# ScalarE instead of GpSimd writes the negated values of each recurrence step, with new written-out orders on all four engines

## The chip, the cores and the metric

One core of one Trainium2 chip runs the whole program. The metric is the device time of one execution in microseconds (us). Engines are named as in the profile: PE is TensorE (PEld its weight loads), DVE is VectorE, ACT is ScalarE, POOL is GpSimd, SP is the engine that issues most DMAs here.

## The reference, cut to what matters

The program is two transformer-like layers on 32 images with text (165 tokens of 256 channels each). The change touches only the third phase, the delta-rule attention and the feed-forward part behind it:

```
# _L1_attn_ref, per batch row b and head h (16 heads, D = 16)
def step(S, inp):
    q_t, k_t, v_t, beta_t = inp
    retrieval = einsum('bhij,bhj->bhi', S, k_t)
    S = S + einsum('bhi,bhj->bhij', beta_t * (v_t - retrieval), k_t)
    o_t = einsum('bhij,bhj->bhi', S, q_t)
    return (S, o_t)
# then x + scan_out @ w_out + b_out, and _L1_ffn_ref: softmax over 8 experts,
# the top expert's product, weighted by its probability
```

The 165 steps are sequential: each needs the state that the one before it left.

## The kernel before, in words

**Layout.** The third phase (`phase_delta`, from line 1451) holds the state as 128 partitions (4 groups of heads times 32 batch rows) by 1024 elements (4 heads of 16x16). Tokens are worked in chunks of 12 steps: 14 chunks, the last with 9 steps. `schedule` (line 1577) runs one `period` per chunk; in each, every engine runs a fixed list of stages in the order in which its own `body` writes them out. The first six periods and the last four are written out, the eight between run as four rounds of a loop with two periods each.

**Five chunks at once.** In the period of chunk `c`, the recurrence runs on `c`; `n2` is two chunks ahead (loads and statistics of its rows), `n1` one ahead (normalisation, the q/k/v/beta product, keys and betas), `p` one behind (output product, residual, statistics, router logits) and `r` two behind (router, expert weights, expert products, output rows).

**The recurrence.** Per step t, DVE runs `retrieve(c, t)`: it multiplies state by key into `mk[t % 2]` (line 2242), reduces 17 columns per row to `rk` (line 2244, 16 products and a 17th that holds the negated value, so that the sum is retrieval minus value), multiplies by beta (`u`, line 2246) and forms the outer product (line 2247). `update(c, t)` then subtracts it from the state (line 2254). The reduction waits for `s_vin`, which `value(c, t)` counts up when the 17th column is written. `value` in turn waits for `s_rk` to reach t-1 within the chunk, so it may run only after the reduction of step t-2, whose buffer it writes.

POOL runs, per step, `times_q` (line 1729: state times query, waits for the new state) and `halves` (line 1741: adds the two halves for PE, which sums the rest in `reduce`). `update(c, t)` on DVE waits until `times_q(c, t-1)` is over, because it overwrites what that reads. POOL also runs `value` (line 1720), `add_base` (1751), `beta_sum` (1757), and `rstd1` and `rstd3` (from 1682 and 1701), short chains that end in the coefficients of the two normalisations.

**Who waits for whom around the change.** ACT evacuates PE's results and scales rows. `exps(r)` needs DVE's `router_a`, and `router_b` on DVE needs `exps`. `router_b` gives the weights that `weigh_tile(r, 0)` on ACT needs. `stats3(p)` on DVE needs `add_base(p)`; `rstd3(p)` needs `stats3(p)`; `norm_d(p)` on ACT and `turn_d(p)` on PE follow. `keys_end(n1)` on DVE needs `key_inverse`; the first `retrieve` of a chunk also needs `betas` (ACT, line 2046). `norm_row(n1, 0)` needs `rstd1`, and from it the chain runs over `turn_norm`, `project` and `projected`.

Of the kernel before, what the change touches and what calls it, by code (L numbers as in the profile page):

```python
# [12 lines left out]
ALU = mybir.AluOpType  # L13
ACT = mybir.ActivationFunctionType
# [1428 lines left out]
CH = 12  # L1443
# [4 lines left out]
HD = HH * DH  # L1448


def phase_delta(nc, A, s_turn, acc_rows, proj_rows, o_rows, out):
# [5 lines left out]
    with ctx:  # L1457
# [208 lines left out]
        def _(pool):  # L1666
# [55 lines left out]
            @stage  # L1722
# [36 lines left out]
            def body(n2, n1, c, p, r):  # L1759
                times_q(c, 0)  # L1760
                value(c, 2)
                halves(c, 0)
                times_q(c, 1)
                value(c, 3)
                halves(c, 1)
                value(c, 4)
# [4 lines left out]
                value(c, 5)  # L1771
                times_q(c, 4)
                value(c, 6)
                value(c, 7)
# [12 lines left out]
                times_q(c, 8)  # L1787
                value(c, 11)
# [15 lines left out]
        def _(pe):  # L1804
# [127 lines left out]
            def body(n2, n1, c, p, r):  # L1932
                if p is not None and p.it is None and p.off == 0:
                    pe.wait_ge(s_ld2, 16 * 4)
                reduce(p, 2)
                turn_norm(n1, 0)
                turn_norm(n1, 1)
                project(n1, 0)
                turn_o(p, 0)
                turn_norm(n1, 2)  # L1940
# [4 lines left out]
                turn_o(p, 2)  # L1945
                project_out(p, 1)
                turn_weights(r)
                turn_pair(r, 0, 0)
                turn_pair(r, 0, 1)
                reduce(c, 0)  # L1950
                project_out(p, 2)
                turn_pair(r, 0, 2)
                turn_pair(r, 0, 3)
                multiply_pair(r, 0, 0)
                multiply_pair(r, 0, 1)
                turn_pair(r, 1, 0)
                multiply_pair(r, 0, 2)
                multiply_pair(r, 0, 3)
                turn_pair(r, 1, 1)
                turn_pair(r, 1, 2)  # L1960
                multiply_pair(r, 1, 0)
                turn_d(p, 0)
                turn_pair(r, 1, 3)
                multiply_pair(r, 1, 1)
                reduce(c, 1)
                multiply_pair(r, 1, 2)
                turn_pair(r, 2, 0)
                turn_d(p, 1)
                turn_pair(r, 2, 1)
                multiply_pair(r, 1, 3)  # L1970
                turn_d(p, 2)
                logits(p, 0)
                multiply_pair(r, 2, 0)
                logits(p, 1)
                turn_pair(r, 2, 2)
                multiply_pair(r, 2, 1)
                turn_pair(r, 2, 3)
                logits(p, 2)
                multiply_pair(r, 2, 2)
# [5 lines left out]
        def _(act):  # L1985
# [137 lines left out]

            def body(n2, n1, c, p, r):
                norm_row(n1, 0)
                norm_row(n1, 1)
                reduced(p, 2)
                normed(n1, 0)
                normed(n1, 1)
                norm_row(n1, 2)  # L2130
                exps(r)
                projected(n1, 0)
                normed(n1, 2)
                turned_o(p, 0)
                projected(n1, 1)
                projected_out(p, 0)
                turned_o(p, 1)
                weigh_tile(r, 0)
                projected(n1, 2)
                turned_weights(r)  # L2140
                projected_out(p, 1)
                turned_o(p, 2)
                turned_pair(r, 0, 0)
                weigh_tile(r, 1)
                turned_pair(r, 0, 1)
                projected_out(p, 2)
                weigh_tile(r, 2)
                turned_pair(r, 0, 2)
                key_squares(n1)
                reduced(c, 0)  # L2150
                turned_pair(r, 0, 3)
                turned_pair(r, 1, 0)
                out_row(r, 0)
                norm_d(p, 0)
                norm_d(p, 1)
                turned_pair(r, 1, 1)
                norm_d(p, 2)
                key_inverse(n1)
                base_row(n1, 0)
                turned_d(p, 0)  # L2160
                beta_logs(n1)
                turned_pair(r, 1, 2)
                base_row(n1, 1)
                turned_pair(r, 1, 3)
                reduced(c, 1)
                base_row(n1, 2)
                betas(n1)
                turned_pair(r, 2, 0)
                turned_d(p, 1)
                out_row(r, 1)  # L2170
                turned_d(p, 2)
                turned_pair(r, 2, 1)
                turned_pair(r, 2, 2)
                logits_out(p)
# [6 lines left out]
        def _(dve):  # L2181
# [124 lines left out]
            def body(n2, n1, c, p, r):  # L2306
# [32 lines left out]

# [68 lines left out]
```

## Time and profile before

| | |
|---|---|
| time, median of 3 runs (range) | 2511.1 us (2509.8 to 2512.16) |
| the profiled execution, its own time | 2513.22 us |
| its span in the profile | 2511.4 us |
| third phase: first to last step of the recurrence | 1306.8 to 2379.9 us of the span |
| what follows the last step | 131.5 us |
| one chunk of the recurrence in the loop | 79.8 to 80.05 us |

How to read it: the span is the time from the first to the last recorded instruction, and about 1.8 us of the execution lie outside it. The recurrence fills 1073 us of the span with DVE instructions that follow each other without a gap worth naming. Before it lie the first two phases, which the change does not touch. After it PE, ACT and DMAs finish the chunks that are still in flight.

### The profile page before, as it was taken

How to read it: one execution, taken by the hardware profiler on the slowest of the kernel's cores; microseconds unless marked ns; L12 is line 12 of the kernel's file. 1: busy time of each engine (PE TensorE's matmuls, PEld its weight loads, DVE VectorE, ACT ScalarE, POOL GpSimd, SP SyncE). 2: the span in 40 equal slices, each digit the busy share in tenths (PEclk: the TensorE clock that was granted, in tenths of full speed). 3: DMA queues.
4: the chain of work that ended last, by engine and by line, in shares of the span. 5: the costliest groups of instructions: out<-in, count | busy, mean ns of one | idle time of the engine just before them, and what ended most of it. 6: DMA issues, size and time to landing. Idle time of an engine off the chain costs nothing.

```text
span 2511.4 us, 27620 instructions
## 1 busy us (share of the span) xinstructions
PE 2006.4 (80%) x8174; PEld 1375.9 (55%) x8174; DVE 1740.5 (69%) x2298; ACT 1106.9 (44%) x2168; POOL 934.6 (37%) x790
## 2 busy tenths in 40 slices
PE   6799999999841699999433579787988889888688
PEld 3466666666521476676311346565656656565566
DVE  2788888888627421210039999999999999999800
ACT  1577878778620222222021335355443544445333
POOL 0000000000000224324217777776767776787600
PEclk8899999999975799999767789898998989899788
DMA  4000000000020023223221222112221222122000
GB/s 141 2 25 13 24 12 24 24 12 23 19 88 0 22 56 99 68 55 65 63 75 51 70 71 74 34 49 72 76 61 32 60 73 74 42 46 61 18 19 9
DMA packets 103608, 119.27 MB, mean 47 GB/s; under 512 B 34903, under 2 KB 93351, under 8 KB 101210
## 3 DMA queue, kind: packets, MB, share of 16 engines
q1 hardware_dynamic: 86534, 101.93, 14.2%
q0 software_dynamic: 11520, 10.85, 2.6%
q10 hardware_dynamic: 5460, 5.41, 0.7%
q8 instruction: 39, 0.64, 0.1%
q14 instruction: 55, 0.45, 0.1%
HBM read 68.60 MB, written 49.52 MB: 47 GB/s over the span
## 4 chain that ended last, share of the span: by engine, by line
DVE 41%; PE 5%; issue 3%; ACT 1%; DMA 1%; SPq 0%; DVEq 0%; POOL 0%; ACTq 0%; POOLq 0%
DVE d_state L2254 9%; DVE d_pk L2244 9%; DVE d_outer L2247 8%; DVE d_mk L2242 8%; PE d_py L1916 2%; DVE d_u L2246 2%; DVE d_mask L2292 1%; DVE d_st L2226 1%; DVE d_pk L2269 1%; PE d_pj L1900 1%; PE d_pj L1818 1%; ACT d_xw L2095 1%; DVE d_pk L2261 0%; DVE d_mask L2295 0%; DMA d_wqkvb<-in_wqkvb 0%
## 5 line engine op out<-in xcount | busy, mean ns | idle before, releaser
L1729 POOL TENSOR_TENSOR d_mq<-d_state,d_qkvb 128x1024 f32<-128x1024 f32 x165 | 389.7, 2362 | 241.3 <-DVE d_state L2254 240.2
L1916 PE MATMUL d_py<-d_wex,d_xt 128*128 128x256 f32 x1344 | 338.1, 402 | 2.4 <-ACT d_xt L2103 2.4
L1916 PEld LDWEIGHTS d_py<-d_wex,d_xt 128*128 128x128 f32 x1344 | 260.6, 201 | 52.8 <-issue 11.9
L2254 DVE TENSOR_TENSOR d_state<-d_state,d_outer 128x1024 f32<-128x1024 f32 x165 | 227.8, 1381 | 5.5
L341 POOL COPY h<-imgs 128x148 f32 (+1 forms) x16 | 6.4, 400 | 601.9 <-DVE xh L907 584.9
L1741 POOL TENSOR_TENSOR d_fold<-d_mq 128x512 f32<-128x512 f32 x165 | 222.4, 1348 | 10.3 <-POOL d_mq L1729 7.7
L2244 DVE TENSOR_REDUCE d_pk<-d_mk 128x64 f32<-128x1088 f32 x165 | 213.6, 1295 | 14.1
L1929 PE MATMUL d_po<-d_fold,d_ident 128*128 128x256 f32 x672 | 173.2, 416 | 62.2 <-POOL d_fold L1741 62.2
L2242 DVE TENSOR_TENSOR d_mk<-d_state,d_pk 128x1024 f32<-128x1024 f32 x165 | 201.2, 1219 | 9.8 <-ACT d_qkvb L2046 5.0
L2247 DVE TENSOR_TENSOR d_outer<-d_u,d_pk 128x1024 f32<-128x1024 f32 x165 | 201.3, 1220 | 5.9 <-DVE d_u L2246 0.2
L1929 PEld LDWEIGHTS d_po<-d_fold,d_ident 128*128 128x128 f32 x672 | 141.7, 213 | 88.9 <-POOL d_fold L1741 46.4
L1818 PE MATMUL d_pj<-d_wqkvb,d_nt 128*128 128x512 f32 x336 | 181.4, 666 | 0.0
L1237 PE MATMUL e_pd<-e_w,e_hid 128*110 128x256 f32 x768 | 177.9, 385 | 0.0
L441 PE MATMUL ps<-ck,wck 128*128 128x330 f32 x512 | 157.1, 443 | 4.6 <-issue 2.6
L1126 POOL DMA_INDIRECT acc_rows<-e_oo,e_cidx x48 | 76.3, 1590 | 222.4 <-issue 190.6
L451 PE MATMUL ps<-hid,wcv 128*128 128x330 f32 x512 | 157.4, 440 | 0.0
L1116 POOL DMA_INDIRECT e_gz<-z_rows,e_cidx x48 | 52.9, 1102 | 274.6 <-issue 250.7
L1237 PEld LDWEIGHTS e_pd<-e_w,e_hid 128*110 128x110 f32 x768 | 130.4, 175 | 44.1 <-issue 16.6
L1222 PE MATMUL e_pu<-e_yt,e_w 128*128 128x330 f32 x512 | 145.0, 444 | 0.0
L1165 ACT ACTIVATE e_hid<-e_pu,e_w 128x330 f32<-128x330 f32 x128 | 68.7, 537 | 169.9 <-PE e_pu L1222 169.9
L2095 ACT ACTIVATE d_xw<-d_dd,d_wm 128x256 f32<-128x256 f32 x336 | 138.4, 496 | 10.6 <-PE d_pj L1900 8.0
L1388 DVE TENSOR_SCALAR e_oo<-e_pd,e_ckept 110x256 f32<-110x256 f32 x48 | 23.2, 483 | 164.6 <-PE e_pd L1237 164.3
(282 smaller groups left out, 3791.7 us busy)
## 6 DMA issues: line engine op xcount, KB each, us to landing
proj_rows<-d_pr SPq DMA_DIRECT2D x42, 512.0 KB, 2.6
d_qkvb<-proj_rows SPq DMA_DIRECT2D x56, 384.0 KB, 6.4
e_w<-in_w SPq DMA_DIRECT2D x8, 1028.0 KB
e_w<-in_w SPq DMA_DIRECT2D x8, 1024.0 KB
d_h<-acc_rows SPq DMA_DIRECT2D x42, 128.0 KB
o_rows<-d_o SPq DMA_DIRECT2D x56, 96.0 KB, 2.1
d_otm<-o_rows SPq DMA_DIRECT2D x42, 128.0 KB, 2.2
out_dram<-d_outb ACTq DMA_DIRECT2D x41, 128.0 KB
```

Of the source, the lines that this page charges most:

```text
L451: last = V.matmul(ps[:, DB + m, 0:NP], wcv[:, f, m * 128:(m + 1) * 128], hid[:, f, :], start=f == 0, stop=f == FT - 1)
L1237: last = V.matmul(pd[0:ROWT, j, 0:C], hid[g][:, f, j * ROWT:(j + 1) * ROWT], w2[s][:, f, :], start=False, stop=f == FT - 1)
L1729: V.tensor_tensor(heads(mq[t % 2][:]), heads(S[:]), along_i(D[c.par][:, t, 0:HD]), ALU.mult).then_inc(s_mq, 1)
L1741: V.tensor_tensor(out, x[:, :, 0:DH // 2], x[:, :, DH // 2:], ALU.add).then_inc(s_fold, 1)
L1818: last = V.matmul(out, x[:, c, :], w[:, c, :], start=False, stop=c == CT - 1)
L1916: last = V.matmul(py[:, 0:C], xt[q % 2][:, n // CT, c, :], wex[:, c, e * C:(e + 1) * C], start=False, stop=q == NQ - 1 and n == 2 * CT - 1)
L1929: last = V.matmul(po[:, 0:C], ident[:], x[:, :, j, :], start=j == 0, stop=j == DH // 2 - 1)
L2095: last = V.activation(xw[(k.par + i) % 2][:, e, :], dd[k.par][:, i, :], ACT.Copy, scale=wm[:, i, e:e + 1])
L2242: l_step.then(V.tensor_tensor(mk[t % 2][:, :, 0:DH].rearrange("p (h i) j -> p h i j", h=HH), heads(S[:]), along_i(k), ALU.mult))
L2244: V.tensor_reduce(rk, mk[t % 2][:], AX.X, ALU.add).then_inc(s_rk, 1)
L2247: l_step.then(V.tensor_tensor(heads(ou[:]), u[:].rearrange("p (h i) -> p h i", h=HH).unsqueeze(3).broadcast_to([128, HH, DH, DH]), along_i ...
L2254: V.tensor_tensor(S[:], S[:], ou[:], ALU.subtract).then_inc(s_st, 1)
```

## The change

`value` moves from POOL's list to ACT's: POOL's `tensor_scalar` by -1 becomes an `activation` Copy with scale -1.0, with the same waits and the same semaphore behind it. The lists of POOL, PE, ACT and DVE are put in another order; SP's list stays. No other operation is added or removed. The diff, cut to what the prediction speaks of:

POOL's list:

```diff
             @stage
-            def value(c, t):
-                if t < steps_of(c):
-                    if t == 0:
-                        pool.wait_ge(s_dl[c.par], c.half(16 * HG, 16 * HG))
-                        pool.sem_inc(s_turn, 1)
-                    wait(pool, s_rk, c.of(CH, t - 1))
-                    pool.sem_inc(s_turn, 1)
-                    V.tensor_scalar(mk[t % 2][:, :, DH:DH + 1], D[c.par][:, t, 2 * HD:3 * HD].unsqueeze(2), -1.0, None, ALU.mult).then_inc(s_vin, 1)
...
                 times_q(c, 5)
                 halves(c, 5)
+                add_base(p)
                 times_q(c, 6)
-                value(c, 8)
-                add_base(p)
                 halves(c, 6)
-                value(c, 9)
+                rstd3(p)
                 times_q(c, 7)
-                value(c, 10)
                 halves(c, 7)
-                rstd3(p)
                 times_q(c, 8)
-                value(c, 11)
+                beta_sum(n1)
                 halves(c, 8)
                 times_q(c, 9)
                 halves(c, 9)
-                beta_sum(n1)
                 times_q(c, 10)
-                value(n1, 0)
                 halves(c, 10)
                 times_q(c, 11)
-                value(n1, 1)
+                rstd1(n2)
                 halves(c, 11)
-                rstd1(n2)
```

PE's list, its start and the place of `reduce(c, 0)`:

```diff
+                turn_norm(n1, 0)
                 reduce(p, 2)
-                turn_norm(n1, 0)
                 turn_norm(n1, 1)
                 project(n1, 0)
+                turn_norm(n1, 2)
                 turn_o(p, 0)
-                turn_norm(n1, 2)
                 project(n1, 1)
                 turn_o(p, 1)
                 project_out(p, 0)
                 project(n1, 2)
-                turn_o(p, 2)
+                reduce(c, 0)
                 project_out(p, 1)
```

ACT's new stage and list:

```diff
+            @stage
+            def value(c, t):
+                if t < steps_of(c):
+                    if t == 0:
+                        act.wait_ge(s_dl[c.par], c.half(16 * HG, 16 * HG))
+                    wait(act, s_rk, c.of(CH, t - 1))
+                    V.activation(mk[t % 2][:, :, DH:DH + 1], D[c.par][:, t, 2 * HD:3 * HD].unsqueeze(2), ACT.Copy, scale=-1.0).then_inc(s_vin, 1)
...
                 norm_row(n1, 0)
                 norm_row(n1, 1)
+                value(c, 2)
+                normed(n1, 0)
+                norm_row(n1, 2)
                 reduced(p, 2)
-                normed(n1, 0)
+                value(c, 3)
                 normed(n1, 1)
-                norm_row(n1, 2)
+                projected(n1, 0)
+                turned_o(p, 0)
                 exps(r)
-                projected(n1, 0)
                 normed(n1, 2)
-                turned_o(p, 0)
                 projected(n1, 1)
+                value(c, 4)
+                weigh_tile(r, 0)
+                turned_o(p, 1)
+                value(c, 5)
...
+                value(n1, 0)
+                logits_out(p)
+                turned_pair(r, 2, 2)
                 betas(n1)
...
+                value(n1, 1)
                 turned_pair(r, 2, 3)
```

The other copies stand at `value(c, 6)` behind `weigh_tile(r, 1)`, 7 behind `turned_pair(r, 0, 1)`, 8 behind `turned_pair(r, 1, 0)`, 9 behind `key_inverse(n1)`, 10 behind `turned_pair(r, 1, 3)` and 11 behind `out_row(r, 1)`. DVE's list:

```diff
                 retrieve(c, 1)
+                router_a(r)
                 update(c, 1)
-                router_a(r)
                 retrieve(c, 2)
                 update(c, 2)
+                retrieve(c, 3)
                 router_b(r)
-                retrieve(c, 3)
...
-                retrieve(c, 8)
                 stats3(p)
                 keys_sums(n1)
+                retrieve(c, 8)
                 update(c, 8)
                 retrieve(c, 9)
                 update(c, 9)
+                stats1(n2)
...
                 update(c, 11)
-                stats1(n2)
                 keys_end(n1)
```

## Rows read from the trace of the kernel before

**Rows 1.** The page's chain that ended last, by engine.
```profile
DVE 41%; PE 5%; issue 3%; ACT 1%; DMA 1%; SPq 0%; DVEq 0%; POOL 0%; ACTq 0%; POOLq 0%
```

**Rows 2.** DVE's waits, 1306 to 2380 us: waiter, releaser, total, times, longest.
```profile
DVE d_mk L2242 <- ACT d_qkvb L2046: 5.0, 1, 5.0
```

**Rows 3.** Groups by line, 1200 to 2450 us: count, busy us, mean ns, idle before.
```profile
L2254 DVE TENSOR_TENSOR d_state<-d_state,d_outer 128x1024 f32<-128x1024 f32 x165 | 227.8, 1381 | 5.5
...
L2284 DVE TENSOR_TENSOR d_lgs<-d_lgt,d_mx 128x24 f32<-128x24 f32 x13 | 27.6, 2125 | 0.4
L2292 DVE TENSOR_SCALAR d_mask<-d_lgs 128x24 f32<-128x24 f32 x13 | 25.4, 1957 | 0.4
...
L2293 DVE TENSOR_TENSOR d_mask<-d_mask,d_rev 128x24 f32<-128x24 f32 x13 | 2.4, 183 | 0.5
...
L1720 POOL TENSOR_SCALAR d_mk<-d_qkvb 128x64 f32<-128x64 f32 x165 | 77.8, 480 | 15.0 <-DVE d_pk L2244 14.7
...
L2039 ACT ACTIVATE d_inv<-d_ss 128x48 f32<-128x48 f32 x14 | 3.2, 231 | 11.1 <-DVE d_ss L2262 11.1
```

**Rows 4.** DVE in order of time, one loop chunk: start, length, line, tiles.
```profile
1925.14 1.87 DVE L2269 TENSOR_TENSOR d_pk<-d_qkvb,d_inv 128x768 f32<-128x768 f32 x1
...
1938.33 2.23 DVE L2284 TENSOR_TENSOR d_lgs<-d_lgt,d_mx 128x24 f32<-128x24 f32 x1
...
1948.91 0.98 DVE L2295 TENSOR_TENSOR d_mask<-d_mask,d_mr 128x24 f32<-128x24 f32 x1
...
1955.65 1.22 DVE L2242 TENSOR_TENSOR d_mk<-d_state,d_pk 128x1024 f32<-128x1024 f32 x1
...
1961.10 1.22 DVE L2242 TENSOR_TENSOR d_mk<-d_state,d_pk 128x1024 f32<-128x1024 f32 x1
...
1982.09 1.08 DVE L2226 BATCH_NORM_STATS2 d_st<-d_h 128x6 f32<-128x256 f32 x3
...
1984.64 1.21 DVE L2254 TENSOR_TENSOR d_state<-d_state,d_outer 128x1024 f32<-128x1024 f32 x1
...
1995.63 2.62 DVE L2254 TENSOR_TENSOR d_state<-d_state,d_outer 128x1024 f32<-128x1024 f32 x1
```

**Rows 5.** POOL in order of time, the same chunk.
```profile
1929.23 1.35 POOL L1686 TENSOR_TENSOR d_rs<-d_rs,d_negh 128x6 f32<-128x6 f32 x1 [0.18 <-POOL d_rs L1683]
...
1938.17 2.35 POOL L1729 TENSOR_TENSOR d_mq<-d_state,d_qkvb 128x1024 f32<-128x1024 f32 x1 [1.52 <-DVE d_state L2254]
...
1969.33 1.27 POOL L1741 TENSOR_TENSOR d_fold<-d_mq 128x512 f32<-128x512 f32 x1 [0.18 <-POOL d_mq L1729]
...
1976.66 2.26 POOL L1741 TENSOR_TENSOR d_fold<-d_mq 128x512 f32<-128x512 f32 x1
...
1995.36 1.82 POOL L1757 TENSOR_TENSOR d_bab<-d_bab,d_bneg 128x768 f32<-128x768 f32 x1
```

**Rows 6.** Stretches: bounds, length, busy of PE, PEld, DVE, ACT, POOL, then PEclk.
```profile
1923.65:2003.70 80.05, 67.66 (x282) 46.58 (x282) 75.88 (x84) 36.62 (x80) 58.03 (x48) 0.89 0.22 59
...
1979.70:1987.10 7.40, 0.02 (x1) 0.00 (x0) 6.99 (x13) 0.71 (x2) 6.12 (x8) 0.68 0.00 0
1987.10:1992.30 5.20, 4.94 (x14) 3.86 (x15) 4.94 (x6) 5.10 (x11) 3.90 (x4) 0.50 0.00 0
```

**Rows 7.** ACT in order of time at the next chunk's start.
```profile
2013.39 1.09 ACT L1996 ACTIVATE d_hn<-d_h,d_shift,d_rs 128x256 f32<-128x256 f32 x2 [0.89 <-POOL d_shift L1694]
2015.58 0.38 ACT L2122 ACTIVATE d_o<-d_po 128x256 f32<-128x256 f32 x1 [1.09 <-PE d_po L1929]
...
2021.36 1.02 ACT L2010 ACTIVATE d_pr<-d_pj 128x1024 f32<-128x1024 f32 x1 [0.60 <-PE d_pj L1818]
```

**Rows 8.** PE at the same place.
```profile
2011.92 3.62 PE L1929 MATMUL d_po<-d_fold,d_ident 128*128 128x256 f32 x16
...
2023.29 0.69 PE L1811 MATMUL d_pt<-d_ident,d_otm 128*128 128x128 f32 x2 [2.05 <-DMA d_otm<-o_rows]
```

**Rows 9.** Last chunk: what the statistics of chunk 12 release, in order of time.
```profile
2381.85 1.09 ACT L2064 ACTIVATE d_dd<-d_h,d_shift,d_rs 128x256 f32<-128x256 f32 x2 [8.83 <-POOL d_shift L1710]
```

More of the change, by code:

```diff
@@ L1944, in body @@
                 project(n1, 2)
-                turn_o(p, 2)
+                reduce(c, 0)
                 project_out(p, 1)
                 turn_weights(r)
+                turn_o(p, 2)
                 turn_pair(r, 0, 0)
                 turn_pair(r, 0, 1)
-                reduce(c, 0)
                 project_out(p, 2)
                 turn_pair(r, 0, 2)
+                multiply_pair(r, 0, 0)
                 turn_pair(r, 0, 3)
-                multiply_pair(r, 0, 0)
                 multiply_pair(r, 0, 1)
@@ L1957, in body @@
                 multiply_pair(r, 0, 2)
+                turn_pair(r, 1, 1)
                 multiply_pair(r, 0, 3)
-                turn_pair(r, 1, 1)
                 turn_pair(r, 1, 2)
@@ L1962, in body @@
                 turn_d(p, 0)
+                multiply_pair(r, 1, 1)
                 turn_pair(r, 1, 3)
-                multiply_pair(r, 1, 1)
-                reduce(c, 1)
                 multiply_pair(r, 1, 2)
                 turn_pair(r, 2, 0)
+                reduce(c, 1)
                 turn_d(p, 1)
@@ L1970, in body @@
                 multiply_pair(r, 1, 3)
+                logits(p, 0)
+                turn_pair(r, 2, 2)
                 turn_d(p, 2)
-                logits(p, 0)
                 multiply_pair(r, 2, 0)
                 logits(p, 1)
-                turn_pair(r, 2, 2)
-                multiply_pair(r, 2, 1)
                 turn_pair(r, 2, 3)
                 logits(p, 2)
+                multiply_pair(r, 2, 1)
                 multiply_pair(r, 2, 2)
@@ L2136, in body @@
+                weigh_tile(r, 0)
+                turned_o(p, 1)
+                value(c, 5)
                 projected_out(p, 0)
-                turned_o(p, 1)
-                weigh_tile(r, 0)
                 projected(n1, 2)
+                weigh_tile(r, 1)
+                value(c, 6)
                 turned_weights(r)
+                turned_o(p, 2)
                 projected_out(p, 1)
-                turned_o(p, 2)
+                reduced(c, 0)
                 turned_pair(r, 0, 0)
-                weigh_tile(r, 1)
+                projected_out(p, 2)
@@ L2145, in body @@
                 turned_pair(r, 0, 1)
-                projected_out(p, 2)
+                value(c, 7)
+                turned_pair(r, 0, 2)
                 weigh_tile(r, 2)
-                turned_pair(r, 0, 2)
+                turned_pair(r, 0, 3)
                 key_squares(n1)
-                reduced(c, 0)
-                turned_pair(r, 0, 3)
                 turned_pair(r, 1, 0)
+                value(c, 8)
                 out_row(r, 0)
+                base_row(n1, 0)
+                base_row(n1, 1)
@@ L2154, in body @@
                 norm_d(p, 0)
+                key_inverse(n1)
+                value(c, 9)
+                turned_pair(r, 1, 1)
+                turned_pair(r, 1, 2)
+                base_row(n1, 2)
+                beta_logs(n1)
                 norm_d(p, 1)
-                turned_pair(r, 1, 1)
+                turned_pair(r, 1, 3)
+                value(c, 10)
+                reduced(c, 1)
                 norm_d(p, 2)
-                key_inverse(n1)
-                base_row(n1, 0)
                 turned_d(p, 0)
-                beta_logs(n1)
@@ L2162, in body @@
[L2162 to L2166, printed above, removed]
-                betas(n1)
[L2168 to L2174, printed above, removed]
+                turned_pair(r, 2, 0)
+                out_row(r, 1)
@@ L2175, in body @@
+                value(c, 11)
+                turned_pair(r, 2, 1)
+                turned_d(p, 1)
+                turned_d(p, 2)
+                value(n1, 0)
+                logits_out(p)
+                turned_pair(r, 2, 2)
+                betas(n1)
+                value(n1, 1)
                 turned_pair(r, 2, 3)
```

7 lines of the change are left out of this document (removed).

## The prediction

> **What bounds the kernel now.** Read the chain that ended last first: DVE carries 41% of the span [rows 1], all of it in the third phase's recurrence. Then DVE's waits between the first and the last step: apart from one of 5.0 us before the first step no wait for another engine is listed [rows 2]. So the recurrence (1073 us) is DVE's instructions end to end, and a copy moved from POOL can only help by making them shorter or fewer. None goes away. The groups by line show which are too long: the same small form takes 0.18 us at line 2293 and 2.1 and 2.0 us at lines 2284 and 2292, and the state's update averages 1.38 us [rows 3] where one free of the cause takes 1.21 [rows 4].
>
> **The cause** is in the order of time. The subtraction of 1938.33 ends at 1940.56 and POOL's product, which began just before it, at 1940.52; the state update of 1995.63 ends at 1998.25, a full update's length after `beta_sum` ends at 1997.18 [rows 4, 5]. The other way round, POOL's fold at 1976.66 takes 2.26 instead of 1.27 us because a state update held the resource [rows 5]. Whoever begins first keeps it to the end of its instruction. DVE's product into `mk` and its reduction show no such excess: 1955.65 to 1961.10 is a whole step of 5.45 us [rows 4]. The Trainium skill states this (SBUF — State Buffer, "Who interferes with whom"): DVE and GpSimd share one pair of ports as an exclusive lock, taken by a DVE instruction with two SBUF inputs or in a two-port mode, and ScalarE never waits on anyone. The trace agrees; the durations here come from its rows.
>
> **The chunk's floor.** One loop chunk takes 80.05 us [rows 6]. Its excess: 2.05 at line 2284; 1.8 to 1.9 at line 2292 (1.957 is the mean with an unhindered one of the tail in it); 0.80 at line 2295; 0.90 at line 2269, 1.87 against an estimated 0.97 if free; and for the state (1.381 - 1.22) x 12 = 1.9 [rows 3, 4]. Together about 7.5, so 72.5 us would be left if DVE never waited for POOL.
>
> **Part 1, the copy leaves POOL.** 165 x 0.48 = 78 us of POOL, 5.8 per chunk [rows 3]. By itself it is worth little. After a state update POOL needs 0.18 + 2.36 + 0.18 + 1.27 = 3.99 us for product and fold [rows 5], and the next update begins 5.45 - 1.24 = 4.21 after the last ended. A copy between the two adds under 0.2 net, since it also fills the gap of 0.18. I take 0.1 to 0.4 us per chunk, inside the sums below.
>
> **Part 2, the copy on ACT.** 12 copies per chunk; the nearest row is a 128x48 ACTIVATE of 0.23 us [rows 3], so 2.8 us per chunk in an engine that is busy 36.6 of 80 [rows 6]. The instructions cost nothing. Its waits may: reduction t on DVE now waits for a place in ACT's list (rival B).
>
> **Part 3, DVE's and POOL's new places**, by a timetable of one chunk; zero is the end of the state update of step 11.
> - `router_a` now stands behind the outer product of step 1, `router_b` behind that of step 3. There POOL's fold (3.99) is over just before (4.18), if POOL is not late. Saved: 2.05 + 1.9 + 0.8 = 4.75, less 0.2 since POOL is late at step 1 (next point).
> - `keys_end` stands directly behind the update and takes the ports first: 0.90 saved. The product of step 11 then ends at 3.2. `rstd1` follows before the fold: four tiny operations, the power (1.35, rows 5) and waits of 0.18, about 3.2 us, in which the update of step 0 (5.3 to 6.5) holds it up by 1. It ends at 7.4, the fold at 8.8, the product of step 0 at 11.15, and the update of step 1, due at 11.2, comes just then. POOL stays a fold behind, and the update of step 1 or 2 pays 0.6 to 1.1. I take 0.8.
> - `add_base` now follows the fold of step 5 directly: it begins at 4.0 and takes 1.8 like `beta_sum` [rows 5], the next update is due at 4.21. Cost 1.5 (before: 0.3). Should its input come late, update 6 passes first and the product of step 6 delays update 7 by about 1.2 instead.
> - `stats3` and `keys_sums` (2.55 us, 1982.09 to 1984.64, rows 4) move one step forward and `rstd3` goes ahead of the product of step 7. Statistics are ready at 1.5 after update 7, `rstd3` ends at 3.9, product at 6.25, fold at 7.7; update 8 is due at 6.8. Cost 0.75.
> - `beta_sum` goes between product and fold of step 8: it ends at 4.4, the update is due at 4.21. Cost 0.1 to 0.3; the fold it displaces is absorbed by `stats1`, now behind update 9. Before: 1.4.
>
> New excess: 0.2 + 0.8 + 1.5 + 0.75 + 0.2 = 3.45. So 72.5 + 3.45 = **76 us per chunk if ACT is never late**, 4.0 saved.
>
> **Part 4, ACT and PE.** Follow the chain from `rstd1`. It ends at 7.4 after the zero (before at about 9, with the rows scaled from 9.7, rows 7). ACT scales, PE turns, then runs `reduce(p, 2)` (3.6, rows 8) once the last fold is there (8.8), and projects (about 4.7): `projected(n1, 0)` from 17.5. Then `turned_o`, which needs rows that went to DRAM and back, 7.3 us after `reduced(p, 2)` [rows 7, 8]: 12.6 + 7.3 = 19.9. `exps(r)` comes behind it at 21, and `router_b` is due at 22.6. `projected(n1, 1)` ends at 26.1, `value(c, 4)` at 26.3, due at 27.0. So the margins are 1.6 and 0.7 us at full clock. But PE now has its idle time at the chunk's start: it was idle for 7.4 us before `turn_d`, where the clock had fallen and stayed at 0.50, which is 1.2 GHz, for the next 5.2 us [rows 6]. With `stats3` a step earlier that idle time goes, and PE instead ends its chunk at about 2.3 and waits to about 8. If the clock is low from there, `reduce(p, 2)` takes up to 3.6 more, `exps` comes near 24 and `value(c, 4)` near 29: DVE waits 2 us in all. I take half, 1.0 per chunk, as the value between 0 and 2. The later copies have 2 to 5 us to spare, and `betas(n1)` ends some 2.5 us before the next chunk needs it.
>
> **Start and tail.** Before the first step `base_row` and two copies stand ahead of `betas`: +1. Chunks 0 and 1 have no router; they gain 0.9 and part of `beta_sum`, together 1.5. The tail follows from `norm_d` of chunk 12 at 2381.85, for which ACT had waited [rows 9]; `stats3` comes 4.85 us (one step's 5.45 less what `rstd3` costs) earlier against its step: -5.
>
> **Sum.** 12 chunks with a router x (4.0 - 1.0) = 36, plus 1.5 + 5 - 1 gives 41.5. 2513.2 - 41.5 = 2471.7 for the profiled execution, which was 2.1 above the median: **2470 us**.
>
> **Rivals.**
> - A, ACT is never late: 12 x 4.0 + 5.5 = 53.5, so 2457; with half of the new collisions missed too (another 20), 2437. For it: the margins at full clock are positive. Against: two of them are under 2 us.
> - B, the copy takes the place of the wait: `value(c, 4)` stands behind `projected(n1, 1)`, hence behind a round trip to DRAM and two projections of PE. It decides once DVE loses 4.5 us per chunk to it (4.0 plus the tail's share). With both projections at half clock (+4.5 each, +3.6 for the reduction, less the 2 us that PE waits for DMA anyway, and 2 of margin) DVE would lose about 6: 12 x 2 - 5.5 = +18, so 2529. For it: 7.4 us of idle halved the clock. Against: it was back after 5.2 us [rows 6], so not all three are hit.
> - C, POOL is late when `router_a` and `router_b` come, and they go on paying for a fold or product: then 2 to 3 of the 4.75 are lost, 12 x 1.0 + 5.5 = 17.5 or less, so about 2495. For it: the fold's end and the router are 0.2 us apart. Against: the router's first operations need no shared port and give POOL 0.2 to 0.6 more.
>
> **How the numbers follow.** Forecast 0.52 (2458 to 2486), A 0.20, C 0.15, B 0.13 (a third of that still between 2495 and 2510). The range holds forecast, A and most of C: 2438 to 2500. About 0.2% (5 us) is what a measurement can tell from no change; beyond it faster 0.84, within 0.06, slower 0.10.
>
> **What would show it.** Lines 2284, 2292 and 2295 near 0.2 us, line 2269 near 0.97, in the groups by line (part 3, against C). The mean of the state's update near 1.48 us, its long ones at steps 6 and 8. DVE's waits: reductions on ACT's copy at step 4 and `router_b` on `exps`, together 10 to 25 us (B if over 55, A if under 5). PE idle at the chunk's start instead of before `turn_d`. The prediction is wrong if the order of ACT stops DVE at other copies, or if POOL's lateness at step 1 doesn't die out by step 3.

## The result, and the profile after

| | |
|---|---|
| time, median of 4 runs (range) | 2491.34 us (2490.41 to 2493.14) |
| the kernel before, on the same chip, median of 4 runs | 2510.55 us (2509.8 to 2512.16) |
| ratio, 95% interval | 0.9923 [0.9906, 0.9941] |
| the profiled execution, its time and span | 2493.14 and 2491.3 us |

The kernel is faster by 19 us. The forecast was 2470, a gain of about 41: the sign was right and the time lies inside the range, but less than half of the gain came. The rows show where the rest is.

The chain that ended last, by engine, after (against [rows 1]):

```profile
DVE 26%; PE 11%; issue 4%; DMA 3%; ACT 2%; POOL 2%; SPq 1%; DVEq 0%; POOLq 0%; ACTq 0%
```

DVE has lost 15 points of the chain. PE has 6 more than before, DMA and POOL 2 each, ACT 1: DVE is no longer busy end to end. DVE's waits between the first and the last step (waiter, releaser: total us, times, longest), where before had one line of 5.0 us [rows 2]:

```profile
DVE d_pk L2242 <- ACT d_mk L2108: 34.3, 12, 5.2
DVE d_sm L2287 <- ACT d_ex L2058: 7.1, 10, 1.4
DVE d_mk L2240 <- ACT d_qkvb L2024: 5.0, 1, 5.0
```

The reduction (now line 2242) waits for ACT's copy, once in nearly every chunk, and `router_b`'s sum for `exps`: 41.4 us that were not there. Groups by line after (count, busy us, mean ns, idle before), lines two less than in [rows 3]:

```profile
L2252 DVE TENSOR_TENSOR d_state<-d_state,d_outer 128x1024 f32<-128x1024 f32 x165 | 240.8, 1459 | 6.3 <-POOL d_mq L1719 1.2
L2108 ACT ACTIVATE d_mk<-d_qkvb 128x64 f32<-128x64 f32 x165 | 50.5, 306 | 30.9 <-DVE d_pk L2242 22.5 <-ACT d_outb L2087 7.9
L2267 DVE TENSOR_TENSOR d_pk<-d_qkvb,d_inv 128x768 f32<-128x768 f32 x14 | 13.5, 965 | 0.4
L2282 DVE TENSOR_TENSOR d_lgs<-d_lgt,d_mx 128x24 f32<-128x24 f32 x14 | 2.6, 182 | 0.5
L2290 DVE TENSOR_SCALAR d_mask<-d_lgs 128x24 f32<-128x24 f32 x14 | 2.5, 178 | 0.5
L2293 DVE TENSOR_TENSOR d_mask<-d_mask,d_mr 128x24 f32<-128x24 f32 x14 | 2.6, 182 | 0.5
```

The router's three lines fell from 27.6 and 25.4 us [rows 3] to 2.6 and 2.5, and the third to 0.182 from 0.98 each [rows 4]; the key product from 1.87 [rows 4] to 0.965. The state's update rose from a mean of 1381 ns [rows 3] to 1459. DVE in order of time in one loop chunk after, some updates and the wait (start, length, [idle before <- releaser]):

```profile
1929.47 1.22 DVE L2252 TENSOR_TENSOR d_state<-d_state,d_outer 128x1024 f32<-128x1024 f32 x1
1935.31 2.30 DVE L2252 TENSOR_TENSOR d_state<-d_state,d_outer 128x1024 f32<-128x1024 f32 x1
...
1954.17 1.29 DVE L2242 TENSOR_REDUCE d_pk<-d_mk 128x64 f32<-128x1088 f32 x1 [2.76 <-ACT d_mk L2108]
...
1967.90 2.62 DVE L2252 TENSOR_TENSOR d_state<-d_state,d_outer 128x1024 f32<-128x1024 f32 x1
...
1982.81 2.17 DVE L2252 TENSOR_TENSOR d_state<-d_state,d_outer 128x1024 f32<-128x1024 f32 x1
```

The long updates are those of steps 1, 6 and 8, and the wait for the copy is at step 4. In every other chunk of the loop update 1 is free and update 2 takes 1.75 us instead. PE in order of time ahead of that wait:

```profile
1932.28 0.69 PE L1789 MATMUL d_pt<-d_ident,d_hn 128*128 128x128 f32 x2 [7.24 <-ACT d_hn L1974]
1932.98 5.55 PE L1907 MATMUL d_po<-d_fold,d_ident 128*128 128x256 f32 x16
...
1946.31 0.44 PE L1789 MATMUL d_pt<-d_ident,d_otm 128*128 128x128 f32 x2 [2.88 <-DMA d_otm<-o_rows]
...
1946.99 3.65 PE L1796 MATMUL d_pj<-d_wqkvb,d_nt 128*128 128x512 f32 x4
```

and ACT at the same place:

```profile
1946.78 0.38 ACT L2029 ACTIVATE d_ot<-d_pt 128x256 f32<-128x256 f32 x1 [2.42 <-PE d_pt L1789]
1947.06 0.21 ACT L2058 ACTIVATE d_ex<-d_lgs 128x24 f32<-128x24 f32 x1
...
1952.91 1.02 ACT L1988 ACTIVATE d_pr<-d_pj 128x1024 f32<-128x1024 f32 x1 [4.94 <-PE d_pj L1796]
1953.84 0.30 ACT L2108 ACTIVATE d_mk<-d_qkvb 128x64 f32<-128x64 f32 x1
```

Read it as one chain. PE idles 7.24 us for the scaled rows, then the last sum of the chunk before (line 1907) takes 5.55 instead of 3.62 us [rows 8]. From its result the rows go to DRAM and back, and `turn_o` waits 2.88 us for them on PE. The second projection stands behind `turn_o` and runs slowly too (3.65 against the usual 1.98, with the clock at 0.53 of full speed in these 3.65 us), and the copy on ACT stands behind the second projection. So `value(c, 4)` comes at 1953.84, when DVE has been idle since 1951.41. The stretches (bounds, length, busy of PE, PEld, DVE, ACT, POOL, then PEclk), the chunk as a whole among them:

```profile
1925.04:1932.28 7.24, 0.00 (x1) 0.01 (x1) 6.73 (x8) 1.04 (x3) 6.47 (x8) 0.84 0.06 18
1932.28:1938.70 6.42, 6.40 (x21) 4.88 (x21) 6.16 (x7) 2.06 (x6) 4.99 (x4) 0.65 0.00 0
...
1924.15:2002.83 78.68, 67.72 (x288) 46.55 (x287) 71.66 (x84) 38.66 (x92) 53.63 (x36) 0.93 0.23 60
```

After the idle time the granted clock is 0.65 on the average of 6.4 us, that is partly at the 1.2 GHz level. One chunk shows what the slow projection is worth: in chunk 2 the second projection took 1.98 us, though PE had waited 2.46 for DRAM. Copy 4 started 28.2 us after the chunk's start, in the chunk shown 29.7, and DVE waited 1.34 us for it. In chunks 3 to 12 that projection took 3.2 to 3.7 and the wait was 2.5 to 2.9. So some 1.5 us of each wait come from the low clock at the projection, and the rest is there without it.

**Where the 20 us of the spans went** (2511.4 to 2491.3). The first step starts at 1310.49 instead of 1306.80: +3.7, of which 2.8 is there already at the load and statistics of the phase's first rows, ahead of anything the change touches. Such shifts come without a cause in the lists: in experiments 4 and 5 below, whose lists are the same up to the first step, it starts at 1309.81 and 1303.56. From the first step to the last, 1073.05 became 1058.8: -14.25. What follows the last step, 131.55, became 122.0: -9.5. In the middle part the four short lines (2282, 2290, 2293 and 2267) give 68.2, the updates take 13.0 back, and the waits (34.3, 7.1 and 0.4 for POOL's product) 41.8: 13.4 of the 14.25.

### The profile page after: what moved, and what is told of

The parts are those of the page before. It is cut to its first block and busy times, and to the rows that moved or that the text cites. A ratio compares the mean times of both kernels' runs of the same rounds, so it can differ in the third digit from the quotient of the medians.

```text
span 2491.3 us, 27540 instructions
## 1 busy us (share of the span) xinstructions
PE 2008.0 (81%) x8174; PEld 1365.9 (55%) x8174; DVE 1684.7 (68%) x2298; ACT 1133.6 (46%) x2333; POOL 882.8 (35%) x625
## 5 line engine op out<-in xcount | busy, mean ns | idle before, releaser
L1719 POOL TENSOR_TENSOR d_mq<-d_state,d_qkvb 128x1024 f32<-128x1024 f32 x165 | 397.9, 2411 | 244.0 <-DVE d_state L2252 242.5
L1894 PE MATMUL d_py<-d_wex,d_xt 128*128 128x256 f32 x1344 | 321.4, 386 | 5.9 <-ACT d_xt L2081 5.9
L1894 PEld LDWEIGHTS d_py<-d_wex,d_xt 128*128 128x128 f32 x1344 | 245.4, 191 | 50.8 <-ACT d_xt L2081 12.0
L2242 DVE TENSOR_REDUCE d_pk<-d_mk 128x64 f32<-128x1088 f32 x165 | 213.6, 1295 | 47.3 <-ACT d_mk L2108 34.3
L2252 DVE TENSOR_TENSOR d_state<-d_state,d_outer 128x1024 f32<-128x1024 f32 x165 | 240.8, 1459 | 6.3 <-POOL d_mq L1719 1.2
L1731 POOL TENSOR_TENSOR d_fold<-d_mq 128x512 f32<-128x512 f32 x165 | 232.4, 1409 | 25.8 <-POOL d_mq L1719 25.8
L1907 PE MATMUL d_po<-d_fold,d_ident 128*128 128x256 f32 x672 | 189.1, 444 | 31.6 <-POOL d_fold L1731 31.5
L1907 PEld LDWEIGHTS d_po<-d_fold,d_ident 128*128 128x128 f32 x672 | 150.8, 229 | 69.6 <-POOL d_fold L1731 35.4
L1796 PE MATMUL d_pj<-d_wqkvb,d_nt 128*128 128x512 f32 x336 | 188.1, 687 | 0.0
L1789 PE MATMUL d_pt<-d_ident,d_hn 128*128 128x128 f32 x84 | 20.3, 336 | 176.5 <-ACT d_hn L1974 135.8
```

What stands on the lines that cost most here:

```text
L1719: V.tensor_tensor(heads(mq[t % 2][:]), heads(S[:]), along_i(D[c.par][:, t, 0:HD]), ALU.mult).then_inc(s_mq, 1)
L1731: V.tensor_tensor(out, x[:, :, 0:DH // 2], x[:, :, DH // 2:], ALU.add).then_inc(s_fold, 1)
L1796: last = V.matmul(out, x[:, c, :], w[:, c, :], start=False, stop=c == CT - 1)
L1894: last = V.matmul(py[:, 0:C], xt[q % 2][:, n // CT, c, :], wex[:, c, e * C:(e + 1) * C], start=False, stop=q == NQ - 1 and n == 2 * CT - 1)
L1907: last = V.matmul(po[:, 0:C], ident[:], x[:, :, j, :], start=j == 0, stop=j == DH // 2 - 1)
L2242: V.tensor_reduce(rk, mk[t % 2][:], AX.X, ALU.add).then_inc(s_rk, 1)
```

## The experiments

The kernel before took 2509.28 to 2510.88 us (medians) on the chips of the experiments, so 2 us between two experiments mean nothing.

The theory: the orders of DVE and POOL bring what Part 3 said; the rest of the gain is lost because `value(c, 4)` stands in ACT's list behind `projected(n1, 1)`, and so behind the DRAM trip on PE. Rivals: the lost part lies in the moved copy itself wherever it stands; or in PE's late start at low clock.

**1. The orders without the move.** After's lists, with the copies on POOL, copy t+2 behind the product of step t:

```diff
 POOL's list
                 times_q(c, 0)
+                value(c, 2)
                 halves(c, 0)
                 times_q(c, 1)
+                value(c, 3)
...
```

> The new orders of all engines, with the copies back on GpSimd: copy t+2 stands behind the product of step t. Theory T (the gain comes from the new places of DVE's small operations and of keys_end, and ScalarE's list gives 41 us of it back as waits): DVE's 34 us of waits for the copy vanish, lines of the router and of keys_end stay short, the state's update gets longer by 0.1 to 0.2 us a step (15 to 30 us in all, since the copy pushes the fold's end from 3.99 towards 4.4 against 4.21): 2465 to 2490. Rival M (moving the copy off GpSimd is what makes the gain): 2500 to 2515, with the router's lines long again.

Measured 2468.93 us, ratio 0.9831 [0.9815, 0.9847]. The orders alone are worth 42 us, and moving the copy to ACT in these orders costs 22 of them. The router's lines are short, as theory T said. Its longer update did not come: the mean is 1362 ns, 16 us in all less than after, where 15 to 30 more were expected; update 6, long in after (2.62 us), takes 1.22 here. DVE's waits in the recurrence:

```profile
DVE d_state L2254 <- POOL d_mq L1729: 13.8, 14, 2.9
...
DVE d_sm L2289 <- ACT d_ex L2080: 9.5, 11, 1.6
```

There is no wait for a copy. POOL is late in its place: the update waits 13.8 us for its product, at step 7 in twelve of the fourteen times.

**2. The move without the orders.** Before's lists; each copy goes into ACT's list at a free place near its time, 4 behind `projected(n1, 0)`, 10 behind `turned_pair(r, 1, 3)`:

```diff
 ACT's list
                 projected(n1, 0)
+                value(c, 4)
...
                 turned_pair(r, 1, 3)
+                value(c, 10)
```

> The orders of before, with only the copies moved to ScalarE, each behind a stage of ScalarE's list that comes one to four steps ahead of its reduction (copy 4 behind projected(n1, 0)). Theory T: the router's and keys_end's lines stay as long as before, the state's update loses 0.1 to 0.4 us a chunk: 2500 to 2512, within a few us of before. Rival M: most of the 19 us gained by the change are here, 2488 to 2496.

Measured 2512.82 us, ratio 1.0011 [1.0001, 1.0021]. In the groups by line the state's update has a mean of 1245 ns, 22 us less than before in all, where the expectation had 0.1 to 0.4 us a chunk, yet the time is the same, since there is a new wait:

```profile
DVE d_pk L2242 <- ACT d_mk L2108: 26.6, 16, 2.2
```

**3. The same, with copy 10 early,** behind `key_inverse(n1)`. It asks whether 2's gain and its wait are one thing.

```diff
 ACT's list
                 key_inverse(n1)
+                value(c, 10)
...
                 turned_pair(r, 1, 3)
-                value(c, 10)
```

> As move_only, with copy 10 behind key_inverse instead of behind turned_pair(r, 1, 3). In move_only DVE waited 2 us for copy 10 just where beta_sum used to hold the ports, and the update's mean fell from 1.38 to 1.245. Theory T (the two waits stand for each other): the wait for the copy falls from 27 to 10 us or less, and the update's mean goes back up towards 1.34, so the time stays within 4 us of 2511: 2505 to 2513. Rival S (the copies off GpSimd save the 22 us for good, and only the wait hid them): 2485 to 2495.

Measured 2514.02 us, ratio 1.0018 [1.0009, 1.0028]. The copies' waits fell to 8.9 us and the update's mean rose to 1344 ns, which is 6 us in all less than before. DVE in order of time in 2:

```profile
1992.31 1.29 DVE L2242 TENSOR_REDUCE d_pk<-d_mk 128x64 f32<-128x1088 f32 x1 [2.10 <-ACT d_mk L2108]
1995.15 1.23 DVE L2252 TENSOR_TENSOR d_state<-d_state,d_outer 128x1024 f32<-128x1024 f32 x1
```

and POOL in 2, same place:

```profile
1992.90 1.81 POOL L1747 TENSOR_TENSOR d_bab<-d_bab,d_bneg 128x768 f32<-128x768 f32 x1
```

and DVE in 3:

```profile
1994.52 2.62 DVE L2252 TENSOR_TENSOR d_state<-d_state,d_outer 128x1024 f32<-128x1024 f32 x1
```

While DVE waits 2.10 us for the copy, `beta_sum` runs and is over before the update; take the wait away and the update waits for `beta_sum` instead, 2.62 as before [rows 4]. The two stand for each other. A shorter mean of an instruction is no gain until the waits beside it are counted.

**4. Copy 4 early.** After, with `value(c, 4)` behind the first projection:

```diff
 ACT's list
                 projected(n1, 0)
+                value(c, 4)
...
                 projected(n1, 1)
-                value(c, 4)
```

> The changed kernel with copy 4 moved from behind projected(n1, 1) to behind projected(n1, 0), ahead of exps(r). Theory T (that place alone makes the waits at step 4, 2.8 us in ten chunks): DVE's waits for the copy fall from 34 to 5 to 8 us and the time by 20 to 28 us: 2463 to 2471. Rival P (the real bound is PE's chain from rstd1 over the low clock and the trip to DRAM; the wait only moves to router_b, to the weights or to betas): less than 10 us gained, 2481 to 2491, with new waits of DVE elsewhere.

Measured 2467.93 us, ratio 0.9824 [0.9808, 0.984]: 23.4 less than after. DVE's waits, and `add_base` on POOL in one chunk:

```profile
DVE d_pk L2242 <- ACT d_mk L2108: 12.0, 21, 1.1
DVE d_pk L2259 <- ACT d_ksq L2002: 8.6, 11, 0.9
...
1952.10 1.81 POOL L1741 TENSOR_TENSOR d_h<-d_wo,d_base 128x768 f32<-128x768 f32 x1 [1.63 <-ACT d_wo L2036]
```

One line in one list gives the 22 us of experiment 1 back. The waits for copies fell from 34.3 to 12.0, not to 5 to 8: copies 5 and 6, behind the same projection, are late now. The update's mean fell to 1363 ns (16 us), since `add_base` now waits for its input (20.4 us in twelve chunks, nothing in after) and lets update 6 pass: 1.22 us instead of 2.62. The 8.6 us of waits for the squares of the keys are new.

**5. Copy 4 and `exps` early.** 4, with `exps(r)` behind `normed(n1, 1)` as well:

```diff
 ACT's list
                 normed(n1, 1)
+                exps(r)
                 projected(n1, 0)
                 value(c, 4)
                 turned_o(p, 0)
-                exps(r)
```

> As the run before, and exps(r) ahead of projected(n1, 0). Theory T: the 7 us of router_b's waits go too: 2456 to 2466, and DVE's waits for ScalarE in the recurrence are under 12 us in all. Rival P: no more than the run before.

Measured 2464.64 us, ratio 0.9814 [0.9793, 0.9835]. The waits for `exps` are gone from the recurrence and those for copies rose from 12.0 to 22.8, most of it at copy 5, behind the same projection. From the first step to the last it takes 1035.2 us against 1032.3 in 4: the 3.3 us between the two medians were not won there. The profiled execution of 5 is 5.5 us shorter than that of 4, and its first step starts 6.3 us sooner. Moving single stages past the late projection shifts the wait to the next one; the lateness itself had to go.

**6. PE starts earlier.** After, with `rstd1(n2)` ahead of the product of step 11, so that the rows are scaled sooner:

```diff
 POOL's list
                 halves(c, 10)
+                rstd1(n2)
                 times_q(c, 11)
-                rstd1(n2)
```

> The changed kernel with rstd1(n2) behind halves(c, 10) instead of behind the product of step 11. Theory C (copy 4 is late because PE's chain begins only when rstd1 is over, 7.4 us into the chunk, after an idle time that lowers the clock): PE's wait for the scaled rows falls from 136 us to under 60, copy 4's wait from 34 to under 10, 2460 to 2475. Rival D (the trip of the reduced rows to DRAM and back sets projected(n1, 1), not PE's start): the wait for copy 4 stays above 20 us, 2480 to 2492.

Measured 2489.23 us, ratio 0.9919 [0.9902, 0.9935]; the waits for copies are unchanged at 33.9 us. PE in order of time:

```profile
1923.75 0.44 PE L1789 MATMUL d_pt<-d_ident,d_hn 128*128 128x128 f32 x2 [3.21 <-ACT d_hn L1974]
1927.97 5.92 PE L1907 MATMUL d_po<-d_fold,d_ident 128*128 128x256 f32 x16 [3.79 <-POOL d_fold L1731]
...
1941.73 0.44 PE L1789 MATMUL d_pt<-d_ident,d_otm 128*128 128x128 f32 x2 [2.94 <-DMA d_otm<-o_rows]
```

PE gets its rows sooner and then waits for the last fold instead: its waits for the rows fell from 135.8 to 88.5 us, not to under 60, and those for the fold rose from 24.2 to 75.6. So the sum starts hardly earlier, 8.3 us after the chunk's start against 8.8. It is still slow, and the wait for DRAM is as long as in after. The start of PE's first transposes is not the cause; the fold, its sum and the trip are the chain, whatever lies ahead of them. What an earlier sum would bring this run does not show.

**7. `turn_o` later.** After, with the transposes of the rows from DRAM behind the second projection, on PE and, with its evacuation, on ACT:

```diff
 PE's list
-                turn_o(p, 0)
                 project(n1, 1)
+                turn_o(p, 0)
 ACT's list
                 projected(n1, 0)
-                turned_o(p, 0)
                 exps(r)
...
                 value(c, 4)
+                turned_o(p, 0)
```

> The changed kernel with turn_o(p, 0) behind project(n1, 1) on PE and turned_o(p, 0) behind copy 4 on ScalarE, so that neither the second projection nor copy 4 nor exps waits for the trip to DRAM. Theory C: PE's 2.9 us of waiting there go, exps comes 3 us and copy 4 3 us earlier, both waits of DVE fall from 41 to under 15 us: 2465 to 2475. Rival D's price would be this same gain, so this run and rstd1_early share the blame between the two. Should neither gain, the place in the list is not what makes copy 4 late.

Measured 2445.39 us, ratio 0.9745 [0.9728, 0.9761]: 46 us less than after. DVE's waits (the one for `exps` lies behind the last step):

```profile
DVE d_sm L2287 <- ACT d_ex L2058: 8.6, 1, 8.6
...
DVE d_pk L2242 <- ACT d_mk L2108: 2.1, 3, 1.0
DVE d_pk L2259 <- ACT d_ksq L2002: 1.2, 3, 0.7
```

and PE in order of time:

```profile
1904.99 0.69 PE L1789 MATMUL d_pt<-d_ident,d_hn 128*128 128x128 f32 x2 [6.20 <-ACT d_hn L1974]
1905.69 6.27 PE L1907 MATMUL d_po<-d_fold,d_ident 128*128 128x256 f32 x16
...
1917.92 0.37 PE L1794 MATMUL d_pj<-d_brow,d_ones 3*128 3x512 bf16 x1 [1.07 <-ACT d_pr L1988]
1918.22 1.98 PE L1796 MATMUL d_pj<-d_wqkvb,d_nt 128*128 128x512 f32 x4
```

PE still idles 6.20 us and its sum is slower than in after (6.27 against 5.55). But the second projection no longer stands behind the DRAM trip, runs at 1.98, and copy 4 is in time. With experiment 4 this settles the cause: the copy stands behind the projection and the projection behind `turn_o`, and breaking either link gives the loss back. The low clock at the sum alone costs DVE nothing. The gain is 20 us more than the 2465 expected at best: the waits for copies and `exps` went almost wholly (39 us, where 26 were expected), and 8 us came from a shorter update (mean 1408 ns), because `add_base` gets its input later, as in 4.

**8. The same with the copies back on POOL,** at the places of 1. It asks what the move is worth once ACT is in time.

```diff
 POOL's list
                 times_q(c, 0)
+                value(c, 2)
                 halves(c, 0)
...
```

> The orders of turn_o_later, with the copies back on GpSimd (copy t+2 behind the product of step t). It asks what the move of the copy is worth once ScalarE is never late. Theory M (the move is worth something, since GpSimd's list is fuller with the copies): the orders alone on GpSimd took 2468.9 with 9.5 us of waits of router_b for exps and 13.8 us of waits of the state's update for GpSimd's product; turn_o_later takes the first away and nothing else, so about 2459, 14 us slower than turn_o_later (2445.4), with those waits of the update for the product still near 14 us. Theory N (the move is worth nothing, as in the orders of before, 1.001): 2445, within 5 us of turn_o_later.

Measured 2446.03 us, ratio 0.9741 [0.9726, 0.9755], against 2445.39 for 7: the move is worth nothing (theory N). The waits of the update for POOL's product, 13.8 us in 1, are 1.6 here, so they had probably come from the late chain as well, which theory M had not seen.

**9. The router alone.** Before, with two stages of DVE's list moved and nothing else:

```diff
 DVE's list
                 retrieve(c, 1)
+                router_a(r)
                 update(c, 1)
-                router_a(r)
                 retrieve(c, 2)
                 update(c, 2)
-                router_b(r)
                 retrieve(c, 3)
+                router_b(r)
```

> The kernel before with one change in DVE's list: router_a behind retrieve(c, 1) and router_b behind retrieve(c, 3), each ahead of the update instead of behind it. Copies stay on GpSimd. Theory T (the places of DVE's small operations alone are the largest part of the gain, about 4.75 us a chunk in 12 chunks): lines 2284, 2292 and 2295 near 0.2 us, 2455 to 2470. Rival Q (GpSimd, with the copies in its list, is late there and goes on holding the ports, and the weights that come 4 us later stop PE): 2485 or more.

Measured 2452.75 us, ratio 0.9771 [0.9755, 0.9787]. Groups by line:

```profile
L2254 DVE TENSOR_TENSOR d_state<-d_state,d_outer 128x1024 f32<-128x1024 f32 x165 | 228.0, 1382 | 4.7
L2269 DVE TENSOR_TENSOR d_pk<-d_qkvb,d_inv 128x768 f32<-128x768 f32 x14 | 23.9, 1705 | 0.0
L2284 DVE TENSOR_TENSOR d_lgs<-d_lgt,d_mx 128x24 f32<-128x24 f32 x14 | 2.6, 183 | 0.5
L2292 DVE TENSOR_SCALAR d_mask<-d_lgs 128x24 f32<-128x24 f32 x14 | 2.5, 178 | 0.5
```

Moving two stages by half a step gives 56.5 us against the kernel before on the same chip, three times what the whole change gave. The three lines' excess was 25.2 + 23.1 + 9.5 = 57.8 us; from the first step to the last the kernel takes 1015.45 us instead of 1073.05, 57.6 less, so all of it came.

**10. The router and the keys.** 9, with `keys_end` directly behind the chunk's last update:

```diff
 DVE's list
                 update(c, 11)
+                keys_end(n1)
                 stats1(n2)
-                keys_end(n1)
```

> The kernel before with the router's two stages moved as in router_only and, beside that, keys_end moved directly behind the last update of the chunk, ahead of stats1; copies on GpSimd. If the exclusive hold of the port pair is all of the cause, line 2269 falls from 1.7 to 0.97 us, 14 times: 10 us less than router_only (2452.8), so 2443. Rival: GpSimd's product, which then begins 1 us later, is late at the update of step 0 or 1 and the gain comes back as a longer update there (state mean up from 1382 by 60 ns): 2453.

Measured 2445.61 us, ratio 0.9742 [0.9727, 0.9757]: 7 us less than 9, where 10 were expected.

```profile
L2269 DVE TENSOR_TENSOR d_pk<-d_qkvb,d_inv 128x768 f32<-128x768 f32 x14 | 13.5, 966 | 1.0 <-ACT d_inv L2041 0.6
...
L2284 DVE TENSOR_TENSOR d_lgs<-d_lgt,d_mx 128x24 f32<-128x24 f32 x14 | 5.8, 413 | 0.5
```

Line 2269 fell from 23.9 to 13.5 us and the update's mean stayed at 1383 ns, but line 2284 rose from 2.6 to 5.8. POOL's fold is now still running when the router's subtraction comes: in one chunk it starts at 1904.15 and takes 1.25 us, the subtraction starts at 1904.75 and takes 0.68. From the first step to the last 6.9 us were saved.

**11. `add_base` between product and fold.** 7, with one stage of POOL moved:

```diff
 POOL's list
                 halves(c, 5)
-                add_base(p)
                 times_q(c, 6)
+                add_base(p)
                 halves(c, 6)
```

> turn_o_later with add_base between product and fold of step 6 instead of behind the fold of step 5. By the forecast's Part 3 add_base at its place costs update 6 of each chunk 1.4 us (2.62 against 1.21), and between product and fold (as beta_sum in step 8) 0.2: 1.2 x 13 = 15 us, so 2430, state mean from 1408 down to about 1315. Rival: the displaced fold makes GpSimd late at step 7, where rstd3 already makes it late: the gain comes back as a longer update 8 (now 0.85, then up to 1.4 plus a wait for the product): 2437 to 2445.

Measured 2437.91 us, ratio 0.9708 [0.9693, 0.9723], the fastest of all: 53 us less than after, but 7.5 less than 7 where 15 were expected. In 7 `add_base`'s input already came late, so update 6 passed first and update 7 paid about 1.1 (the fallback named in Part 3). In eight chunks of 7 update 7 takes 2.32 us, here 1.23. The update's mean fell from 1408 to 1362 ns, 7.6 us in all, about the gain.

**12. `rstd3` behind the fold too.**

```diff
 POOL's list
-                rstd3(p)
                 times_q(c, 7)
                 halves(c, 7)
+                rstd3(p)
                 times_q(c, 8)
```

> add_base_later with rstd3 behind the fold of step 7 instead of ahead of its product. rstd3's place costs update 8 0.85 us in each chunk; behind the fold it is over before that update is due: 0.85 x 13 = 11 us less than add_base_later, so 2419. Rival: the coefficients come 2.5 to 4 us later, norm_d and turn_d with them, and the logits of the chunk or ACT's later copies (10, 11) become late: DVE waits for a copy appear at steps 10 to 1, and the tail after the last step is 3 us longer: 2425 to 2440.

Measured 2455.57 us, ratio 0.9779 [0.9766, 0.9793]: 18 us slower than 11. The rival came, and dearer than it said. The update's mean is 1251 ns, 18 us less than in 11, near a free one's 1.22; DVE's waits:

```profile
DVE d_pk L2242 <- ACT d_mk L2108: 16.8, 15, 2.7
DVE d_mk L2240 <- ACT d_qkvb L2024: 15.8, 11, 5.0
...
DVE d_state L2252 <- POOL d_mq L1719: 7.4, 11, 1.6
```

and ACT in order of time at a chunk's end:

```profile
1888.93 0.38 ACT L2100 ACTIVATE d_o<-d_po 128x256 f32<-128x256 f32 x1 [4.14 <-PE d_po L1907]
...
1892.53 0.32 ACT L2108 ACTIVATE d_mk<-d_qkvb 128x64 f32<-128x64 f32 x1 [0.83 <-ACT d_outb L2087]
...
1897.45 0.19 ACT L2053 ACTIVATE d_lgt<-d_po 128x24 f32<-128x24 f32 x1 [3.42 <-PE d_po L1796]
...
1898.08 0.83 ACT L2024 ACTIVATE d_qkvb<-d_bab 128x768 f32<-128x768 f32 x1
```

With `rstd3` late, PE brings its sum and the logits late, ACT stands 4.14 and 3.42 us for them in the last steps, and copy 11 (1892.53) and `betas` (1898.08), queued behind, keep DVE waiting. The waits for copies and `betas` are up by 14.2 and 10.8 us against 11, those for POOL's product by 6.2: 31 against 18 us saved. In all it takes 11.1 us more from the first step to the last than 11, and 5.7 more behind the last step (125.0 against 119.3), where the expectation had 3.

## Why the prediction was partly right

The step that failed is the price of ACT's waits in Part 4; the rest of the sum came out near what was measured.

**What bounds the kernel, and the cause**: right. One reading was loose: the update of 1995.63 ends 1.07 us after `beta_sum` does, which is less than a full update's 1.22. Experiment 9 shows the hold of the shared resource by itself: the same instructions take 0.18 us when POOL's product does not run. The Trainium skill (SBUF — State Buffer, "Who interferes with whom") says that only this pair of ports contends and that ScalarE is never held; the trace agrees, with 294 to 328 ns for all 165 copies on ACT, whatever POOL and DVE did.

**Part 1, the copy leaves POOL, 0.1 to 0.4 us per chunk**: small, as it said, but no run shows a gain. Against the kernel before on their chips, experiments 2 and 3 are 2 and 5 us slower; 7 against 8 is within 1 us. What it described can be seen in experiment 3 alone, whose updates are 6 us shorter than before, and 8.9 us of waits for the copies take that back.

**Part 2, instructions on ACT cost nothing, their waits may**: right. The copy takes 306 ns, not about 230.

**Part 3, the timetable**: right. The excess of updates 1, 6 and 8 in the chunk shown is 1.07 + 1.39 + 0.94 = 3.4 us, where the terms were 0.8, 1.5 and 0.75, and 0.2 for `beta_sum`, which shows no cost. In every other chunk of the loop 0.5 at update 2 stands for the 1.07 at update 1, which Part 3 had named as the other case. The router's 4.75 and the key product's 0.90 came in full. The mean update was forecast at 1.48 and is 1.459. Over the recurrence the instructions are 55.2 us shorter, where the forecast has 12 x 4.0 + 1.5 = 49.5. With the wait at copy 4, the floor of 72.5 + 3.4 + 2.76 makes 78.7, as measured (78.68).

**Part 4, the step that failed**: "I take half, 1.0 per chunk, as the value between 0 and 2". It gave 12 us; the waits were 34.3 + 7.1 = 41.4, or 3.4 per chunk. The place was right (copy 4, and `router_b` on `exps`), and so was the mechanism, idle PE, low clock, DRAM trip: PE's waits for the rows ahead of `turn_d` fell from 101.4 to 14.8 us, and those at the chunk's start rose from 35.6 to 135.8. Only the size was wrong. Three parts make it up. The low clock is there in the chunks of the loop alike, so there was no half to take: the case written out beside it ("`value(c, 4)` near 29") measured 29.7. But that case too had only 2 us per chunk, 24 in all. The wait for DRAM gives PE a second idle stretch, behind which the second projection takes 3.65 instead of 1.98; the forecast slowed the sum alone, by up to 3.6, where it lost 1.9. The kernel before has the same thing in three of ten chunks, among them that of [rows 8]: behind its 2.05 us of waiting the projection at 2024.87 took 3.78 us. And chunk 1 lost 5.2 us. The margins of 1.6 and 0.7 us were smaller than the one slow sum they stood against.

**Start**: +1 was forecast and +3.7 measured, of which 2.8 ahead of the phase's own work. The first step starts anywhere from 1303.6 to 1309.9 in the experiments, so +1 can be neither confirmed nor refuted, and what moves it is open. **Tail**: -5 forecast, -9.5 measured. The rows of chunk 12 that ACT scaled at 2381.85 [rows 9], 2.0 after the last step, are scaled from 2365.65 on, 3.6 before it: 5.6, near the forecast's 4.85. The other 3.9 are not explained, but they need no move of `stats3`: the tail of experiments 2, 3, 9 and 10, where it stays in its place, is 127.6 to 128.9, 2.7 to 4.0 us shorter than before.

**The sum.** 41.5 less 29.4 (waits) less 2.7 (start) plus 5.7 (instructions) plus 4.5 (tail) makes 19.6, where the spans differ by 20.1.

**Rivals.** A (ACT never late) fell: its time needed waits under 5 us. What it described was reached by experiment 7, at 2445. B named the mechanism of the lost part, but its point of 4.5 us per chunk was not reached. Its sum does not come out either: 4.5 + 4.5 + 3.6 - 2 - 2 makes 8.6, not about 6. C (POOL late at the router) fell: lines 2282 and 2290 are at 0.18.

## What to carry to other kernels

When two engines share a resource by whole instructions, look for short instructions with long durations and move them by half a step, behind something that the other engine does not overlap: two lines of one list were worth 57 us here, more than the whole change. When an instruction that the bounding engine waits for goes into another engine's list, follow what stands ahead of it there down to the slowest trip (here fold, sum at low clock, DRAM, projection); a margin smaller than that trip's spread was lost in every round of the loop here, not in half of them. And read means together with waits: in experiments 2 and 12 the updates became 22 and 18 us shorter, yet the one kernel was no faster and the other 18 us slower.

## What the runs showed that was not expected

A wait can cost nothing: the 2.10 us for the copy in experiment 2 lay where `beta_sum` would have held the update (2.62 against 1.23) anyway. The granted clock's fall can be free as well: the sum took 6.27 us in experiment 7 against 5.55 in after, 3.62 at full clock, and that kernel is 46 us faster. And the orders of the kernel before with three stages moved (experiment 10, 2445.6) are as fast as the new orders with their flaw mended (experiment 7, 2445.4).
